# The gate of a mixture-of-experts layer as three f16 products, one slot later, and two VectorE subtractions in the other order

**Profile.** The page is one execution under the profiler, slowest core; times in us unless marked ns, Lnnn a source line. Parts: engine busy times, 40 slices in busy tenths (PEclk is TensorE's granted clock), DMA queues, the critical chain, the costliest instruction groups (busy, mean ns, idle before and its releaser), DMA issues. The chain is left out here.

```text
span 1011.9 us, 46451 instructions
## 1 busy us (share of the span) xinstructions
PE 966.9 (96%) x13544; PEld 798.6 (79%) x13544; DVE 879.6 (87%) x3910; ACT 832.9 (82%) x2468; POOL 735.2 (73%) x1154
## 2 busy tenths in 40 slices
PE   5999999999999999999999999996799999999996
PEld 4788888988889898898888988885466766666665
DVE  5999999999999999999999999999866566665555
ACT  5888999999999999999999999994577667676563
POOL 7777777777777777777777777775478767677674
PEclk9999999999999999999999999997799999999999
DMA  3998888988888888888888888887321232221122
GB/s 114 170 160 165 168 173 169 172 171 169 173 169 172 169 170 171 169 172 173 169 172 168 171 174 168 173 165 129 63 45 46 59 74 52 64 63 42 46 60 64
DMA packets 458833, 134.96 MB, mean 133 GB/s; under 512 B 434336, under 2 KB 452768, under 8 KB 458784
## 3 DMA queue, kind: packets, MB, share of 16 engines
q1 hardware_dynamic: 457920, 132.18, 67.0%
q10 hardware_dynamic: 864, 2.16, 0.6%
HBM read 16.58 MB, written 4.19 MB: 21 GB/s over the span
## 5 line engine op out<-in xcount | busy, mean ns | idle before, releaser
L484 ACT ACTIVATE probs<-neg,negmax 128x120 f32<-128x120 f32 x1024 | 320.3, 387 | 50.5 <-DVE negmax L520 50.1
L520 DVE CUSTOM_DVE_ANT_0 neg<-bk_s,bias_sb 128x120 f32<-128x120 f32 x1024 | 226.2, 274 | 4.8 <-PE bk_s L678 2.4
L325 POOL CAST parts<-probs 128x480 f16<-128x480 f32 x256 | 152.3, 595 | 98.9 <-ACT probs L484 98.8
L333 POOL TENSOR_TENSOR parts<-o_sb,parts 128x256 f16<-128x256 f32 x256 | 173.1, 676 | 49.5 <-ACT parts L449 49.4
L1302 POOL TENSOR_TENSOR hid<-hid_f,hid 128x512 f16<-128x512 f32 x127 | 168.5, 1333 | 41.2 <-ACT hid L1250 40.0
L678 PE MATMUL bk_s<-qk 64*128 64x120 f32 x2048 | 181.4, 295 | 7.7 <-issue 3.8
L597 DVE TENSOR_TENSOR parts<-probs,parts 128x480 f16<-128x480 f32 x256 | 171.7, 671 | 0.0
L678 PEld LDWEIGHTS bk_s<-qk 64*128 64x128 f32 x2048 | 135.1, 186 | 29.9 <-issue 9.1
L1344 DVE TENSOR_TENSOR hid_f<-bk_u,silu 128x512 f32<-128x512 f32 x127 | 87.5, 690 | 81.8 <-POOL hid L1302 37.9
L441 ACT COPY qk<-bk_a 128x496 f32<-128x496 f32 x256 | 146.5, 572 | 2.2 <-PE bk_a L665 2.2
L721 PE MATMUL bk_o<-v_hi,w_f 120*128 120x65 f16 x1024 | 121.5, 196 | 3.4 <-DVE o_sb L570 2.1
(11 more groups left out here) (207 smaller groups left out, 3456.7 us busy)
## 6 DMA issues: line engine op xcount, KB each, us to landing
y_all<-y SPq DMA_DIRECT2D x124, 64.0 KB, 2.0
wst<-ffn_w SPq DMA_DIRECT2D x64, 96.0 KB, 2.5
w_f<-parts SPq DMA_TRANSPOSE x264, 3.7
x_sb<-x SPq DMA_DIRECT2D x64, 64.0 KB, 2.3
out<-x_sb SPq DMA_DIRECT2D x16, 256.0 KB, 2.2
ctx_f<-ctx_t SPq DMA_DIRECT2D x64, 60.0 KB, 2.4
w_f<-wqkv_t ACTq DMA_DIRECT2D x3, 512.0 KB, 4.8
x_in<-wp_t ACTq DMA_DIRECT2D x1, 512.0 KB, 6.3
```

The lines of the kernel that those rows point to most:

```text
L325: pool.tensor_copy(p_parts[g][:, 0, :, 0:K], probs[g % 2][:, :, :]).then_inc(p_hi_ready, 1)
L333: pool.tensor_tensor(o_parts[g5][:, 1, :, :], o_sb[g5 % 2][:, :, :], o_parts[g5][:, 0, :, :], ALU.subtract).then_inc(o_lo_ready, 1)
L484: e = nc.scalar.activation(probs[g % 2][:, i, :], neg[g % 2][:, i, :], ACT.Exp, bias=negmax[g % 2][:, i:i + 1], scale=-1.0)
L520: r = nc.vector.tensor_tensor_reduce(out=neg[g % 2][:, i, :], in0=bk_s[i % 2][:, (i // 2) * K:(i // 2 + 1) * K], in1=bias_sb[:, :], scale= ...
```

**Starting point.**

- median of 3 executions: 1013.92 us (1013.63 to 1016.43)
- profiled execution, its own time: 1014.1 us
- span of its profile: 1011.9 us
- TensorE (PE) busy: 966.9 us, 96%
- VectorE (DVE) busy: 879.6 us, 87%
- ScalarE (ACT) busy: 832.9 us, 82%
- GpSimd (POOL) busy: 735.2 us, 73%

**Computes.**

```python
# S = 128 tokens, D = 128, 64 batches, context of 120, 16 heads of 64, E = 8 experts
x = x + xattn(layernorm(x), ctx, ctx, bias, Wq, Wk, Wv, Wp)
z = layernorm(x)
logits = einsum('bsd,ed->bse', z, gate_w)      # gate_w: (8, 128)
affinity = softmax(logits, axis=-1)
gating, idx = top_k(transpose(affinity), 32)   # per expert, 32 of 128 tokens
x_in = z[idx]                                  # then silu(x_in Wg) * (x_in Wu), times Wd
x = x + scatter_add(gating * expert(x_in))
```

**Modification.** The gate's weights are scaled by 256 and split into f16 halves once. The gate of a batch takes the halves `xg_hi` and `xg_lo` that were already made for the experts, turns both in f16 in group 0 of slot t for batch t-5 (before: the f32 values of batch t-4 in group 2), and multiplies in three f16 products in group 1 (before: one f32 product in group 3). ScalarE's copies move with them, and the drain has one slot more. Two more slots are written out ahead of the loop. On VectorE the lower half of the probabilities comes ahead of the lower half of the FFN weight in group 2. A slot in which nothing of the layernorm is left skips its part of it.

```diff
+GSCALE = 256.0
-FRONT = 5
-DRAIN = 4
+FRONT = 7
+DRAIN = 5
-        x2T = sb("x2T", [D, S], F32)
+        x2T = sb("x2T", [D, 2, S], F16)
+        gate_hi, gate_lo = sb("gate_hi", [D, E], F16), sb("gate_lo", [D, E], F16)
# GpSimd, per slot
+                if not live(t + 1) and not live(t - 4):
+                    return
# ScalarE
+                    nc.scalar.activation(gate_hi[:, :], gate_sb[:, :], ACT.Copy, scale=GSCALE).then_inc(gate_hi_ready, 1)
                 if gw == 2:
-                    if live(tw - 4):
-                        act.wait_ge(x2T_written, tw - 3)
                     if live(tw + 1):
...
-                    if live(tw - 4):
-                        if some(tw - 4):
-                            act.wait_ge(logits_written, tw - 4)
-                        nc.scalar.copy(x2T[:, :], x2_turned).then_inc(x2T_ready, 1)
-                if gw == GROUPS - 1 and live(tw - 4):
-                    act.wait_ge(logits_written, tw - 3)
-                    nc.scalar.copy(logits[:, tw - 4, :], gate_out).then_inc(logits_ready, 1)
+                if gw == 0 and live(tw - 5):
+                    act.wait_ge(x2T_written, tw - 4)
+                    if some(tw - 5):
+                        act.wait_ge(logits_written, tw - 5)
+                    nc.scalar.copy(x2T[:, :, :].rearrange("p a b -> p (a b)"), x2_turned).then_inc(x2T_ready, 1)
+                if gw == 2 and live(tw - 5):
+                    act.wait_ge(logits_written, tw - 4)
+                    nc.scalar.activation(logits[:, tw - 5, :], gate_out, ACT.Copy, scale=1.0 / GSCALE).then_inc(logits_ready, 1)
# VectorE
                 if g == 1 and live(t - 4):
                     dve.wait_ge(rstd_ready, t + 2)
                     if some(t - 4):
-                        dve.wait_ge(x2T_written, t - 4)
-                    if some(t - 4):
                         dve.wait_ge(xg_ready, t - 4)
...
+                b1, g1 = behind(t, g, 1)
+                if live(b1):
+                    dve.wait_ge(p_hi_ready, 4 * b1 + g1 + 1)
+                    nc.vector.tensor_tensor(p_parts[g1][:, 1, :, 0:K], ...).then_inc(p_lo_ready, 1)
                 if g == 2 and live(t):
...
                     nc.vector.scalar_tensor_tensor(out=ffn_lo[:, at], ...).then_inc(ffnw_ready, 1)
-                b1, g1 = behind(t, g, 1)
-                if live(b1):
-                    dve.wait_ge(p_hi_ready, 4 * b1 + g1 + 1)
-                    nc.vector.tensor_tensor(p_parts[g1][:, 1, :, 0:K], ...).then_inc(p_lo_ready, 1)
...
+                    dve.wait_ge(gate_hi_ready, 1)
+                    nc.vector.scalar_tensor_tensor(out=gate_lo[:, :], in0=gate_sb[:, :], scalar=GSCALE,
+                                                   in1=gate_hi[:, :], op0=ALU.mult, op1=ALU.subtract).then_inc(gate_ready, 1)
# TensorE
                 if g == 2:
-                    if some(upto(t - 4)):
-                        pe.wait_ge(logits_ready, upto(t - 4))
...
-                    if live(t - 4):
-                        if some(t - 4):
-                            pe.wait_ge(x2T_ready, t - 4)
-                        pe.wait_ge(xn2_ready, t - 3)
-                        nc.tensor.transpose(x2_turned, xn2[:, :], ident[:, :]).then_inc(x2T_written, 1)
                     if live(t + 1):
+                        if some(upto(t - 5)):
+                            pe.wait_ge(logits_ready, upto(t - 5))
...
-                if g == GROUPS - 1 and live(t - 4):
-                    pe.wait_ge(x2T_ready, t - 3)
-                    if live(t + 1):
-                        pe.wait_ge(xT_ready, t + 2)
-                    nc.tensor.matmul(gate_out, x2T[:, :], gate_sb[:, :],
-                                     start=True, stop=True).then_inc(logits_written, 1)
+                if g == 0 and live(t - 5):
+                    pe.wait_ge(xg_ready, t - 4)
+                    if live(t):
+                        pe.wait_ge(xT_ready, t + 1)
+                    if some(t - 5):
+                        pe.wait_ge(logits_ready, t - 5)
+                    nc.tensor.transpose(x2_turned[:, 0:S], xg_hi[:, t - 5, :], ident_h[:, :])
+                    nc.tensor.transpose(x2_turned[:, S:2 * S], xg_lo[:, t - 5, :], ident_h[:, :]).then_inc(x2T_written, 1)
+                if g == 1 and live(t - 5):
+                    if isinstance(t, int) and t == 5:
+                        pe.wait_ge(gate_ready, 1)
+                    pe.wait_ge(x2T_ready, t - 4)
+                    nc.tensor.matmul(gate_out, x2T[:, 0, :], gate_hi[:, :], start=True, stop=False)
+                    nc.tensor.matmul(gate_out, x2T[:, 0, :], gate_lo[:, :], start=False, stop=False)
+                    nc.tensor.matmul(gate_out, x2T[:, 1, :], gate_hi[:, :],
+                                     start=False, stop=True).then_inc(logits_written, 1)
```

More of the change, by code:

```diff
@@ L145, in attention @@
         bk_a, bk_o, bk_y, bk_m = (bank(n) for n in ("bk_a", "bk_o", "bk_y", "bk_m"))
-        xn_turned, x2_turned, gate_out = bk_m[:, 0:128].bitcast(F16), bk_m[:, 128:256], bk_m[:, 256:256 + E]
+        xn_turned, x2_turned, gate_out = bk_m[:, 0:128].bitcast(F16), bk_m[:, 128:256].bitcast(F16), bk_m[:, 256:256 + E]
         loaded_wv, loaded_wq, loaded_wk = sem("loaded_wv"), sem("loaded_wq"), sem("loaded_wk")
@@ L188, in x_in0_part @@
                         bk_gather[q][:, 0:2 * E * CAP].rearrange("p (i a b) -> p i a b", i=2, a=E))
+        gate_hi_ready, gate_ready = sem("gate_hi_ready"), sem("gate_ready")
         logits_written, logits_ready = sem("logits_written"), sem("logits_ready")
@@ L524, in step @@
                     r.then_inc(neg_ready, 1)
-                if g == 0:
+                if g == 0 and (live(t + 1) or live(t - 4)):
                     if live(t + 1):
@@ L585, in step @@
                                             ALU.subtract, ALU.mult).then_inc(xn2_ready, 1)
+                b1, g1 = behind(t, g, 1)
+                if live(b1):
+                    dve.wait_ge(p_hi_ready, 4 * b1 + g1 + 1)
+                    nc.vector.tensor_tensor(p_parts[g1][:, 1, :, 0:K], probs[g1 % 2][:, :, :],
+                                            p_parts[g1][:, 0, :, 0:K], ALU.subtract).then_inc(p_lo_ready, 1)
                 if g == 2 and live(t):
@@ L592, in step @@
                                                    op0=ALU.mult, op1=ALU.subtract).then_inc(ffnw_ready, 1)
-                b1, g1 = behind(t, g, 1)
-                if live(b1):
-                    dve.wait_ge(p_hi_ready, 4 * b1 + g1 + 1)
-                    nc.vector.tensor_tensor(p_parts[g1][:, 1, :, 0:K], probs[g1 % 2][:, :, :],
-                                            p_parts[g1][:, 0, :, 0:K], ALU.subtract).then_inc(p_lo_ready, 1)
                 if isinstance(t, int) and t == 1 and g == 0:
```

**After the run.** New time over old: 1.0066, so slower.

| | before | after |
|---|---|---|
| median | 1014.04 us (1013.63 to 1016.43, 4 runs) | 1021.42 us (1020.89 to 1023.45, 4 runs) |
| profiled execution, its span | 1011.9 us | 1019.5 us |

The ratio is 1.0066 with a 95% interval of 1.0052 to 1.0080: slower by about 7 us, well clear of the noise.

The account below looks back on a forecast made before the run. The prediction took VectorE's own work to bound the attention loop, with TensorE having slack. Sum: 1013.9 - 1 (small shifts) + 1.1 (1 at the attention's end, 0.1 for a subtraction at the start) = 1014.0 us, range 1004 to 1018.5.

Parts of the forecast that it names:

- VectorE's own work sets the 10.5 us that a slot takes: Attention loop: VectorE, busy 597.37 of 600 us without gaps, sets the pace, so the slot stays at 10.5 us.
- the term of the sum that let the loop stay within 1 us: Attention loop: the slot stays at 10.5 us, with 1 us taken off the total for small shifts.
- TensorE's relief brings nothing: Gate on TensorE: saves 0.13 us per slot, hidden behind VectorE; if it counts, 1006 us; chance of faster 0.33.
- two VectorE instructions only change places and cost nothing: Third group of the loop's slot: VectorE keeps every instruction, two change places, and the slot stays at 10.5 us.
- 1 us more before the experts: End of attention: the last batch's turn, copy, gate and copy begin only after its lower half, adding 1 us.
- written-out slots run slowly: Ahead of the loop: two more written-out slots, 12.0 against 10.5 us each, cost 3 us: 1017 us; chance of slower 0.23.

**Why the prediction was wrong.**

The prediction was 1014.0 us, no change; the time rose from 1014.0 to 1021.4 us, outside the range that ended at 1018.5 us.

The main cause of the loss is where SyncE's loop body lies in its program. SyncE issues all the DMAs of the attention and was busy with it without a pause: a turn of its loop (two slots) took 21.07 us, and that was the period of the pipeline. The change writes out two more slots ahead of the loop, which moves SyncE's loop body from instructions 117 to 210 of its program to 171 to 264. A body that lies across the step from instruction 210 to 211 pays about 0.11 us at that step and 0.13 us more at the branch back, in every turn. The period rose to 21.26 us, and the loop lost 6.2 us from slot 8 to slot 62. This is shown by runs: with SyncE's two extra slots alone put into the kernel before, its 27 turns took 575.5 us instead of 569.1 us and it was slower by a ratio of 1.0049 (1022.1 against 1016.2 us); with them taken from SyncE alone in the changed kernel, the turns took 568.8 us; with 42 idle waits that pushed the body wholly behind the step, the changed kernel's turns took 569.3 us, and it was 2.2 us over the kernel before instead of 7; 8 such waits made the kernel before 3.6 us slower. Why the step costs time stays open; the traces have no load of code in these turns.

Point by point:

- **"VectorE's own work sets the 10.5 us that a slot takes" failed**, and with it the term of the sum that let the loop stay within 1 us: it lost 6.2 us. It was read from 597.37 us of busy time in 600 and from rows without a gap. VectorE's slot is 10.42 us where nothing holds it up, against 10.54 us in the loop before: its instructions take longer in some slots than in others, and the longer times count as busy. (In the changed kernel the lower half of the FFN weight took 0.73 us where GpSimd's cast of the probabilities was already running, and 0.34 to 0.35 us otherwise.) The pace came from an engine that the table of busy times does not list. The trace of the kernel before already had it: 14 DMA issues, 15.82 us, in each turn of 21.07 us, and the rest of the turn filled with SyncE's small instructions.
- **"TensorE's relief brings nothing" was right, its size was not.** Estimated at 0.13 us per slot, it was 0.24 us: the gate fell from 0.30 to 0.06 us, since three products of 8 columns start 0.02 to 0.05 us apart. It turned into waiting. In the changed kernel with 42 idle waits ahead of SyncE's loop, with the loop's turns back at 21.09 us, TensorE waited 5.6 us for the turned probabilities from 100 to 690 us, against 1.2 us before.
- **That two VectorE instructions only change places and cost nothing was right.** With the old order put back the changed kernel took 1022.4 us, ratio 1.0061 to the kernel before, against 1.0066 for the whole change.
- **"1 us more before the experts" held up.** From the last transpose to the first product of the experts it took 13.7 us instead of 12.3 us, 1.4 us. The gate's chain now begins only behind the lower half of the last batch.
- **The way to slower, "written-out slots run slowly", named the right edit and the wrong mechanism.** The written-out slots themselves did not run more slowly: from the first transpose of slot 5 to that of slot 7 it is 22.2 us where they are written out and 23.0 us where they are the first turn of the loop, and the first transpose of slot 8 was issued at 101.5 us before and 100.8 us after. That this stretch is slow because the pipeline fills fits, but was not tested. What the two slots cost, they cost in the loop behind them, nearly all of it each turn anew, and so 6.2 us and not 3.

The sum of the span's 7.6 us: 0.7 us won up to slot 8 (within the 3 us by which that point varies between the profiles), 6.2 us lost in the loop, 0.3 us won in the drain, 1.4 us lost at the gate's end, and 0.9 us in the experts, whose program is the same. That last 0.9 us was not tested.

The Trainium skill, "Perfetto Trace Analysis", section "What 'DMA-bound' means", lists as one case the sequencer that issues the DMAs, whose track is then filled with DMA slices while the window shown is descriptor generation and not data movement. This trace agrees in part: DMA issues fill 15.8 of 21.1 us, and the rest goes to the small instructions between them.

The Trainium skill, "Runtime: NRT & Kernel Launch", section "Instruction fetch mechanics", says that instructions are fetched in blocks of 256, of which two are held, that crossing a block's end is mostly hidden, and that a taken branch to a target outside of what is held makes a stall. Here a step at a fixed place cost about 0.11 us, and the branch back across it 0.13 us more, on an engine that has no slack, and the trace has no load of code in those turns. So a stall for a target that is no longer held is not what the trace shows. That the step behind instruction 210 is the end of such a block, with instructions of the launch ahead of the kernel's own, was not shown, and neither was where the next such step lies.

**What to carry to other kernels.**

Look at the queue that issues the DMAs as an engine like the others, and add up one turn of its loop: where issues and small instructions fill the period, neither TensorE nor VectorE sets the pace, however busy they look. Read an engine's own need from its shortest slot and not from its busy share. When a change lengthens a program ahead of a loop, on any engine, compare the loop's period and the time of its branch before and after; if they have moved, shift the loop body with a few idle instructions before judging the change itself.

**What the runs showed of the hardware that was not expected.**

- A loop body of 94 instructions on SyncE has a cheap place and a dear one. Wholly ahead of the step behind instruction 210 or wholly behind it, the branch took 0.144 or 0.168 us and no other instruction stalled; across it, the branch took 0.27 to 0.28 us and the instruction at that step 0.16 to 0.18 us instead of 0.05 to 0.07 us, in five kernels whose bodies lay at three different places across it. Their traces have no load of code between 150 and 650 us.
- One issue of a transposing DMA of 12 blocks of 128x128 f16 held SyncE for 1.44 us, one of a plain 60 to 96 KB load for 0.47 to 0.67 us in the turn shown.
- A VectorE subtraction of 128x192 f32 took 0.34 to 0.35 us, and 0.73 us or more in each of the 11 slots in which GpSimd's cast of 128x480 was already running when it began.
- Three f16 products of 8 columns added 0.06 us to TensorE's time where one f32 product of 8 columns had added 0.30 us.
- `nop` instructions put next to other `nop`s on SyncE left no records. Of the 0.36 us by which the turn grew, 0.32 us are a move, the branch and the stall, so little time can be theirs.
